# The last group of a grouped mixture-of-experts and attention kernel is run in two halves of two samples

### What does this kernel compute?

```python
def _L2_cond_ref(hidden_states, type_label, wi, wo, swi, swo, g1, g2):
    x = hidden_states
    s0 = _dense(x, swi[0], swo[0])          # relu(x @ wi) @ wo, F = 512
    s1 = _dense(x, swi[1], swo[1])
    h = jax.nn.relu(jnp.einsum('bsd,bdf->bsf', x, wi[type_label]))
    eo = jnp.einsum('bsf,bfd->bsd', h, wo[type_label])
    gate_in = jnp.concatenate([eo[:, 0], s0[:, 0], s1[:, 0]], axis=-1)
    w = jax.nn.softmax(jax.nn.relu(gate_in @ g1) @ g2, axis=-1)[:, :, None, None]
    return eo * w[:, 0] + s0 * w[:, 1] + s1 * w[:, 2]

def _L3_cond_ref(query, key, value, braak_embed, braak_stages):
    q = query + braak_embed[braak_stages][..., None]
    attn = jax.nn.softmax(jnp.einsum('bsd,btd->bst', q, key), axis=-1)
    return jnp.einsum('bst,btd->bsd', attn, value)

x = x + _L2_cond_ref(x, ...)
x = x + _L3_cond_ref(x, side, side, ...)
```

### Which lines change?

The last step of the pipeline (attention of group 6 beside the experts of group 7) is written anew as `halves`. It makes two passes over the 12 chunks, the first with samples 0 and 1, the second with samples 2 and 3, so it has 24 chunks of half the columns; the shared experts' matmuls have 256 columns in place of 512 and there are twice as many. Gate, mix, scores and softmax of the early half are put between the late half's chunks, on PE, ACT and DVE, together with the scores, softmax and attention of group 6, which now come at chunks 16 to 23 of 24. `back` transposes the early half's weights, attends it, and does the rest for samples 2 and 3 alone. The late half takes its x2 into the mix on DVE; the mix of both halves goes to a buffer of its own, `x3_last`. The early half's query is added on POOL. Some functions are given a range of samples (`gate1`, `gate2`, `gate3`, `shares` on DVE, `scores2` on PE) and otherwise stay as they are. In the diff, "..." also stands for deleted lines of the old `back` functions, which are in the listing above, and for the float32 matmuls of the selected expert, which are as before but over two samples.

```diff
+            return (fb, fb, hb[0], hb[1])[b] if last(g) else kb
+        def pv_bank(g, b):
+            return (fb, fb, hb[2], hb[3])[b] if last(g) else kb
+        def half_of(i):
+            return HALVES[i // CH]
+        def acc_last(i):
+            return ab[((NG - 1) * EX + i // FC) % 2]
...
-            step(fixed(NG - 2), fixed(NG - 1), None)
+            halves(fixed(NG - 2), fixed(NG - 1))
@@ block.gpsimd @@
+            def halves(gb_, gm):
+                step(gb_, gm, None)
+                pool.wait_ge(x3_sb, EX * GS * gm.n + EX * GS // 2)
...
+                nc.gpsimd.tensor_tensor(qt[:, HALVES[0], :], x3_last[:, HALVES[0], :], emb_in[gm.p][:, HALVES[0], :],
+                                        ALU.add).then_inc(qt_sb, 1)
@@ block.scalar @@
+            def hidden_last(g, i):
+                act.wait_ge(h_ps, CH * g.n + i + 1)
...
+                samples = half_of(i)
+                dst = h_sel[i % NH] if i % CH < FC else h_hi[i % NH][:].rearrange("p (b s) -> p b s", b=GS)
+                nc.scalar.activation(flat(dst, samples), flat(hb[i % NH], samples), ACT.Relu).then_inc(h_sb, 1)
+            def expert_out_last(g, i):
+                e, samples = i % CH // FC, half_of(i)
+                act.wait_ge(hid_used, CH * g.n + i + 1)
+                act.wait_ge(x3_sb, EX * GS * (g.n - 1) + GS * (e + 1))
+                nc.scalar.copy(eo[:, e, samples, :].rearrange("p b s -> p (b s)"),
+                               flat(acc_last(i), samples)).then_inc(eo_sb, 1)
+            def gate_last(g, q):
+                act.wait_ge(gsh_sb, g.n + 1 + q)
+                nc.scalar.activation(gexp[:, HALVES[q], :], gsh[:, HALVES[q], :], ACT.Exp).then_inc(gexp_sb, 1)
...
+            def halves(gb_, gm):
+                early, late = HALVES
+                for i in range(2 * CH):
+                    hidden_last(gm, i)
+                    if i == 1:
+                        gate(gb_)
+                    if i == 6:
+                        expert_out_last(gm, FC - 1)
+                    if i == 10:
+                        expert_out_last(gm, 2 * FC - 1)
+                    if i == 14:
+                        expert_out_last(gm, 3 * FC - 1)
+                    if i == 16:
+                        exp2(gb_, early)
+                    if i == 17:
+                        gate_last(gm, 0)
+                    if i == 18:
+                        expert_out_last(gm, 4 * FC - 1)
+                        exp2(gb_, late)
+                    if i == 21:
+                        copy_p2t(gb_)
+                        exp2(gm, early)
+                    if i == 22:
+                        expert_out_last(gm, 5 * FC - 1)
             def back(g):
...
+                early, late = HALVES
+                act.wait_ge(hid_used, CH * (g.n + 2))
+                e, acc = EX - 1, acc_last(2 * CH - 1)
+                nc.scalar.copy(eo[:, e, late, 0:1], acc[:, late, 0:1]).then_inc(token0_sb, 1)
+                copy_p2t(g, early)
+                nc.scalar.copy(eo[:, e, late, 1:], acc[:, late, 1:]).then_inc(eo_sb, 1)
+                gate_last(g, 1)
+                act.wait_ge(gw_sb, g.n + 2)
+                nc.scalar.activation(x3_last[:, 3, :], eo[:, 0, 3, :], ACT.Identity,
+                                     scale=gw[:, 3, 0:1]).then_inc(share0_sb, 1)
                 exp2(g, one(2))
                 exp2(g, one(3))
                 copy_p2t(g, one(2))
                 copy_p2t(g, one(3))
@@ block.vector @@
+            def hidden_low_last(g, i):
+                dve.wait_ge(h_sb, CH * g.n + i + 1)
+                cols = slice(half_of(i).start * S, half_of(i).stop * S)
+                nc.vector.scalar_tensor_tensor(out=h_lo[i % NH][:, cols], in0=flat(hb[i % NH], half_of(i)), scalar=0.0,
+                                               in1=h_hi[i % NH][:, cols].bitcast(F32), op0=ALU.max,
+                                               op1=ALU.subtract).then_inc(hl_sb, 1)
+            def shares_last(g, e):
+                for b in (0, 1):
+                    if e:
+                        dve.wait_ge(x3_sb, EX * GS * g.n + 2 * (e - 1) + b + 1)
+                    add_share_last(g, b, e, x3_last if e else x2t[g.p])
+            def add_share_last(g, b, e, to):
+                nc.vector.scalar_tensor_tensor(out=x3_last[:, b, :], in0=eo[:, e, b, :], scalar=gw[:, b, e:e + 1],
+                                               in1=to[:, b, :], op0=ALU.mult, op1=ALU.add).then_inc(x3_sb, 1)
...
+            def halves(gb_, gm):
+                early = HALVES[0]
+                for i in range(2 * CH):
+                    if i % CH >= FC:
+                        hidden_low_last(gm, i)
+                    if i == 0:
+                        gate1(gb_)
+                    if i == 2:
+                        gate2(gb_)
+                        gate3(gb_)
+                        shares(gb_, 0)
+                    if i == 6:
+                        shares(gb_, 1, early)
+                    if i == 8:
+                        shares(gb_, 1, HALVES[1])
+                    if i == 11:
+                        shares(gb_, 2)
+                    if i == 15:
+                        gate1(gm, early, fb)
+                    if i == 16:
+                        max2(gb_)
+                    if i == 17:
+                        gate2(gm, early, fb)
+                        gate3(gm, early)
+                    if i == 18:
+                        shares_last(gm, 0)
+                    if i == 19:
+                        shares_last(gm, 1)
+                        shares_last(gm, 2)
+                    if i == 20:
+                        norm2(gb_)
+                    if i == 21:
+                        max2(gm, early)
+                    if i == 22:
+                        norm2(gm, early)
+                result(gb_)
             def back(g):
...
+                early, late = HALVES
+                done = EX * GS * g.n + EX * GS // 2
+                gate1(g, late, kb, 1)
+                gate2(g, late, kb, 1)
+                gate3(g, late, 1)
+                dve.wait_ge(eo_sb, EX * (g.n + 2))
+                add_share_last(g, 2, 0, x2t[g.p])
+                for e in (1, 2):
+                    dve.wait_ge(x3_sb, done + e)
+                    add_share_last(g, 2, e, x3_last)
+                dve.wait_ge(share0_sb, 1)
+                add_share_last(g, 3, 1, x3_last)
+                dve.wait_ge(x3_sb, done + EX + 1)
+                add_share_last(g, 3, 2, x3_last)
                 max2(g, one(2))
+                result_last(g, early)
                 max2(g, one(3))
                 norm2(g, one(2))
                 norm2(g, one(3))
...
+                result_last(g, one(2))
+                result_last(g, one(3))
@@ block.tensor @@
+            def hid_last(g, i):
+                samples, c = half_of(i), i % CH
+                e, k = c // FC, c % FC
+                cols = slice(k * 128, (k + 1) * 128)
+                dst = hb[i % NH]
+                pe.wait_ge(h_sb, CH * g.n + i + 1 - NH)
+                if i < NH:
+                    pe.wait_ge(hl_sb, (CH - FC) * g.n + i + 1 - NH)
+                elif (i - NH) % CH >= FC:
+                    pe.wait_ge(hl_sb, (CH - FC) * (g.n + (i - NH) // CH) + (i - NH) % CH - FC + 1)
...
+                    x = slice(samples.start * S, samples.stop * S)
+                    nc.tensor.matmul(flat(dst, samples), swi_h[:, e - 1, cols], x2h[g.p][:, x], start=True, stop=False)
+                    nc.tensor.matmul(flat(dst, samples), swi_h[:, e - 1, cols], x2l[g.p][:, x], start=False, stop=False)
+                    m = nc.tensor.matmul(flat(dst, samples), swi_l[:, e - 1, cols], x2h[g.p][:, x],
+                                         start=False, stop=True)
+                m.then_inc(h_ps, 1)
+            def outp_last(g, i):
+                samples, c = half_of(i), i % CH
+                e, k = c // FC, c % FC
+                acc = acc_last(i)
+                if k == 0:
+                    pe.wait_ge(eo_sb, EX * g.n + i // FC - 1)
...
+                else:
+                    pe.wait_ge(hl_sb, (CH - FC) * (g.n + i // CH) + c - FC + 1)
+                    x = slice(samples.start * S, samples.stop * S)
+                    hh, hl = h_hi[i % NH][:, x], h_lo[i % NH][:, x]
+                    nc.tensor.matmul(flat(acc, samples), swo_h[:, e - 1, k, :], hh, start=k == 0, stop=False)
+                    nc.tensor.matmul(flat(acc, samples), swo_l[:, e - 1, k, :], hh, start=False, stop=False)
+                    m = nc.tensor.matmul(flat(acc, samples), swo_h[:, e - 1, k, :], hl, start=False, stop=k == FC - 1)
+                m.then_inc(hid_used, 1)
...
+            def gate1_last(g, q):
+                bank = (fb, kb)[q]
+                if q:
+                    pe.wait_ge(out_rdy, GS * (g.n + 1))
+                for e in range(EX):
+                    if q and e == EX - 1:
                         pe.wait_ge(token0_sb, 1)
```

(122 more changed lines are left out.)

117 lines of the change are left out of this document (31 added, 86 removed).

### Where does the old version spend its time?

How to read it: one execution, slowest core, us unless ns; L and a number is a source line. 1 busy time by engine, 2 the same in 40 slices (tenths; PEclk the granted TensorE clock), 3 DMA queues, 4 the chain that set the end, 5 groups by cost and what they waited for, 6 DMA issues and landing times.

```text
span 221.2 us, 5234 instructions
## 1 busy us (share of the span) xinstructions
PE 210.7 (95%) x1341; PEld 183.7 (83%) x1341; DVE 141.7 (64%) x494; ACT 126.8 (57%) x321; POOL 57.7 (26%) x94
## 2 busy tenths in 40 slices
PE   5979999999999999999999999999999999999944
PEld 1569888998899889998899889988899899987823
DVE  1716864886649763886658763886558672846383
ACT  2547654667556755667456755667457753556231
POOL 3404402332142302341242302341232302140020
PEclk9999999999999999999999999999999999999995
DMA  5799994603049801796049801894059401231101
GB/s 141 244 366 391 345 269 168 236 4 47 1 133 339 239 9 47 243 361 59 0 152 373 174 13 47 263 349 53 31 165 366 53 0 60 86 39 9 52 0 47
DMA packets 18065, 33.06 MB, mean 149 GB/s; under 512 B 2938, under 2 KB 3714, under 8 KB 18050
## 3 DMA queue, kind: packets, MB, share of 16 engines
q1 hardware_dynamic: 15856, 28.65, 36.2%
q0 software_dynamic: 2048, 4.20, 12.4%
q10 hardware_dynamic: 146, 0.03, 0.1%
HBM read 30.78 MB, written 2.10 MB: 149 GB/s over the span
## 4 chain that ended last, share of the span: by engine, by line
PE 94%; DVE 3%; issue 1%; ACT 1%; POOL 0%; ACTq 0%; DVEq 0%; POOLq 0%
PE hb L857 14%; PE ab L907 13%; PE ab L916 7%; PE ab L915 7%; PE ab L914 7%; PE hb L893 7%; PE hb L894 7%; PE hb L892 7%; PE kb L951 3%; PE kb L938 3%; PE fb L851 3%; PE fb L840 3%; PE kb L926 2%; PE kb L944 1%; PE fb L833 1%; PE ab L797 1%
## 5 line engine op out<-in xcount | busy, mean ns | idle before, releaser
L633 DVE SCALAR_TENSOR_TENSOR h_lo<-hb,h_hi 128x512 fp32r<-128x512 f32 x64 | 43.2, 687 | 20.8 <-ACT h_hi L422 20.1
L422 ACT ACTIVATE h_hi<-hb 128x512 fp32r<-128x512 f32 x64 | 36.9, 600 | 13.1 <-PE hb L894 11.8
L907 PEld LDWEIGHTS ab<-h_sel,wo_in 128*128 128x128 f32 x256 | 32.8, 191 | 2.1
L857 PE MATMUL hb<-x2t,wi_in 128*128 128x128 f32 x256 | 33.5, 280 | 0.3 <-DVE x2t L627 0.3
L907 PE MATMUL ab<-h_sel,wo_in 128*128 128x128 f32 x256 | 33.7, 275 | 0.0
L857 PEld LDWEIGHTS hb<-x2t,wi_in 128*128 128x128 f32 x256 | 31.0, 192 | 1.2 <-issue 0.5
L892 PE MATMUL hb<-x2h,swi_h 128*128 128x512 f32 x64 | 29.0, 453 | 0.0
L346 POOL TENSOR_TENSOR x2l<-x2t,x2h 128x512 fp32r<-128x512 f32 x8 | 10.5, 1314 | 70.3 <-ACT x2h L415 70.3
L914 PE MATMUL ab<-h_hi,swo_h 128*128 128x512 f32 x64 | 26.5, 415 | 0.0
L916 PE MATMUL ab<-h_lo,swo_h 128*128 128x512 f32 x64 | 25.4, 397 | 0.0
L915 PE MATMUL ab<-h_hi,swo_l 128*128 128x512 f32 x64 | 25.3, 396 | 0.0
(11 more groups left out here) (171 smaller groups left out, 360.8 us busy)
## 6 DMA issues: line engine op xcount, KB each, us to landing
wi_in<-in_wi SPq DMA_DIRECT2D x32, 256.0 KB, 4.2
wo_in<-in_wo SPq DMA_DIRECT2D x32, 256.0 KB, 5.4
x_in<-in_x SPq DMA_DIRECT2D x8, 256.0 KB, 5.9
wsub<-in_subj_wt POOLq DMA_DIRECT2D x32, 64.0 KB, 3.5
kt<-in_sidet SPq DMA_DIRECT2D x8, 256.0 KB, 5.6
side_in<-in_side SPq DMA_DIRECT2D x8, 256.0 KB, 5.8
emb_in<-in_embed POOLq DMA_DIRECT2D x32, 64.0 KB, 3.4
xt_in<-in_xt SPq DMA_DIRECT2D x7, 256.0 KB, 5.7
```

The lines of the kernel that those rows point to most:

```text
L422: nc.scalar.activation(dst, flat(hb[c % NH]), ACT.Relu).then_inc(h_sb, 1)
L633: nc.vector.scalar_tensor_tensor(out=h_lo[c % NH][:], in0=flat(hb[c % NH]), scalar=0.0, in1=h_hi[c % NH][:].bitcast(F32), op0=ALU.max, op1 ...
L857: m = nc.tensor.matmul(hb[k % NH][:, b, :], wi_in[g.p][:, b, k * 128:(k + 1) * 128], x2t[g.p][:, b, :], start=True, stop=True)
L907: m = nc.tensor.matmul(acc[:, b, :], wo_in[g.p][:, b, k, :], h_sel[c % NH][:, b, :], start=k == 0 and b == 0, stop=k == FC - 1, skip_group ...
```

### How fast was the old version?

| | before |
|---|---|
| time, median of 3 runs (range) | 222.66 us (222.33 to 222.75) |
| the profiled execution: its time, its span | 222.93 us, 221.2 us |
| TensorE matmuls busy | 210.7 us, 95% of the span |
| VectorE busy | 141.7 us, 64% |
| ScalarE busy | 126.8 us, 57% |
| GpSimd busy | 57.7 us, 26% |
| share of the chain of waits that ended last | PE 94%, DVE 3%, ACT 1%, issue 1% |
| DMA | 33.06 MB, 149 GB/s over the span |

### Did it help?

The edit cost 1.2% of the run time.

| | before | after |
|---|---|---|
| time, median (range) | 222.50 us (222.32 to 222.75, 4 runs) | 225.16 us (224.21 to 226.10, 4 runs) |
| ratio, 95% interval | | 1.0119 (1.0066 to 1.0171) |
| the profiled execution: time, span | 222.93 us, 221.2 us | 224.52 us, 222.7 us |
| PE, DVE, ACT busy | 210.7, 141.7, 126.8 us | 210.9, 142.9, 128.4 us |
| first hidden matmul of the last group starts | 185.30 us | 183.84 us |

A forecast was written before the change was run, and what follows sets the result against it. TensorE was taken to bound the kernel up to the last expert matmul, then a chain of small steps through DVE, ACT and PE. 0.8 + 1.2 + 5.2 - 3.4 = 3.8 us on 222.66 made 226.4, range 222.8 to 229.0.

The forecast's parts named there:

- The part behind the experts: From the last expert matmul to the last output add: chain falls from 11.8 us to about 8.4, 3.4 less.
- TensorE's added work: Last group's expert part: 0.8 us for more, narrower matmuls and 1.2 us for the early half's gate and scores.
- twice the number of half as wide matmuls: On PE in the last group: 48 matmuls of 512 columns become 96 of 256, an estimated 0.8 us more.
- The early half's gate and scores: On PE, in the late half of the last group: they add 1.2 us.
- The waits of TensorE: In the late half: PE stands still about 4 us at group 6's transposes and a further 1 us; summed as 5.2.
- relus that ACT's exponentials hold back: Late half, chunks 17 and 22: ACT's exponentials delay the relus, so PE stands still a further 1 us.
- The hold-back on chunk 17: ACT's exponentials hold back this chunk's relus; with chunk 22 it costs PE 1 us.
- That on chunk 22: ACT's exponentials hold back this chunk's relus; with chunk 17 it costs PE 1 us.
- The lower clock: The late half's stall may lower TensorE's clock (0.71 where PE was mostly idle); counted only in the range's upper end.
- the shares of the early half and the order on DVE: Late half: group 6's transposes wait for its normalization, which follows six shares on DVE; PE stands still about 4 us.

### Why was the prediction right, and what was mis-sized?

The forecast was 226.4 us in a range of 222.8 to 229.0, slower with a chance of 0.77; measured were 225.16 us against 222.50, 1.2% slower. The direction, the place and the mechanism (TensorE waits for VectorE's queue) were right; that the sum came near is partly luck, since two terms were off in opposite ways. The main cause of the outcome is that TensorE stood still for 3.2 us in the late half of the last group, 2.83 of them before group 6's transposes, whose input DVE made behind four shares of the early half, and then worked 3.5 us at a granted clock of 0.51, about half of full. With seven DVE operations left out ahead of those transposes (four shares of the early half and three of group 6's four normalizations, 1.8 us), and TensorE's work unchanged, the kernel took 222.38 us instead of 225.16, the wait fell to 1.11 us and the granted clock stayed at 1.00.

Term by term, from the first hidden matmul of the last group to the last output add in the two traces:

- The part behind the experts was to fall from 11.8 to 8.4 us, 3.4 less. It fell from 11.78 to 8.24, 3.5 less. Some 0.4 of this goes with the clock: in two kernels with the same steps behind the experts that part took 8.6 us, at a granted clock of 0.88 and 0.80 instead of 0.96.
- TensorE's added work was put at 2.0 us, 0.8 of it for twice the number of half as wide matmuls. It was about 1.4 to 1.6. The expert part grew by 6.42 us, 3.23 are waits and 1.58 the lower clock, which leaves 1.6. The early half's gate and scores take 1.2 us of that by the starts of their matmuls at a granted clock of 1.00 (0.59, 0.14 and four scores of 0.11), just as forecast. The 0.8 was too much. Matmuls of 512 columns start 0.235 us apart and those of 256 columns 0.118, so halving cost almost nothing; with only the two passes, and group 6's attention spread so that nothing waits, the expert part took 22.19 us instead of 22.01.
- The waits of TensorE were put at 4 us before the transposes and 1 us for relus that ACT's exponentials hold back (the sum has 5.2 for the two, 0.2 more than it names). They were 2.83 and 0.40. This is the term that was mis-sized. DVE's operations were priced by their lengths, but follow each other faster: a low part of 0.42 us was followed 0.34 us later, and four shares took 1.05 us together (203.54 to 204.59), 0.26 each where 0.36 was put. Over the five low parts and six shares ahead of the transposes that is about 0.9 us, an estimate from these distances; the rest of the 1.2 us is not accounted for. The hold-back on chunk 17 came: its low part, the early half's gate behind it and chunk 18's low part behind that on DVE were all late, and TensorE waited 0.40 us for the last of them. That on chunk 22 did not reach TensorE, which had other matmuls to do.
- The lower clock was named, but only for the upper end of the range. It belongs into the likeliest case: after the 2.83 us without a matmul the granted clock was 0.51 for 3.5 us, where the same matmuls took 3.58 us instead of the 2.00 they took when twelve matmuls of zeros filled the stall. That is 1.6 us. The two errors nearly cancel, and that is the lucky part: 4.8 us of waits and clock measured, 5.2 of waits forecast.
- Sum: 1.6 + 3.2 + 1.6 - 3.5 = 2.9 us in the traces, 2.7 in the times, 3.8 forecast.

Not all of the stall is due to the early half's work. The forecast blamed the shares of the early half and the order on DVE. But with the early half's gate, mix and attention put back behind the experts, TensorE still waited 1.50 us at the same place and the kernel took 224.34 us. The change had also moved group 6's own scores to chunk 16 of 24 and left five half-sized chunks up to its transposes (before, four whole ones), for a maximum, four exponentials and four normalizations with relus between them. When, in the kernel with the two passes alone, these were spread over chunks 15 to 22, the wait vanished and the kernel took 223.08 us. So the stall has two layers: about 1.5 us from group 6's chain being placed too close, and about 1.3 us on top of it from the early half's work in the same queue, with which the fall of the clock came. With only group 6's normalization put ahead of the early half's last shares and the early half's scores two chunks later, the kernel took 224.27 us; the wait went from 2.83 to 1.29 us, but 1.2 us of waits for low parts appeared later, behind the early half's exponentials on ACT.

The Trainium skill, in "TensorE: Matmul & The Clock Gate", section "HAM oscillation — how this bites in real kernels", warns that waits between groups of matmuls throttle the engine, so that the next group starts at half rate. The traces agree for the wait of 2.83 us (0.51 behind it), and show no fall for waits of 1.50, 1.29 and 1.11 us (1.00 behind each). The length of the last wait does not decide alone: behind the experts, with waits before it too, TensorE waited 2.31 us for group 7's first normalization both in the kernel before and in that with the two passes alone, and the granted clock over the matmuls right behind it was 0.90 and 0.50.

What stays open: with the stall filled by twelve matmuls of zeros the kernel was 0.86 us faster in one trace and 0.5 in the medians (224.66 us, whose interval overlaps with that of the changed kernel), so how much of the 1.6 us of clock reaches the end is known only roughly. Whether the full change, with group 6 spread over more chunks, would beat the kernel before was not tried.

### What carries over to other kernels?

When work is moved from an idle tail to a place beside a busy engine, add up not only that engine's load but the chain of the helpers in their own order: what stands in their queues ahead of the result that the busy engine needs next, counted in units of its work per chunk. Halving the chunks halves the time that a distance in chunks gives to such a chain: group 6's had four whole chunks before, five halves were too few, and seven were enough. And price a stall of some 3 us of TensorE at more than its length, since the matmuls behind it may run at the lower clock; filled with idle matmuls it cost 0.9 us less in one trace here, and 0.5 less in the medians, which the noise does not set apart.

### What did the runs show of the hardware that was not expected?

At the granted clock of 1.00 float32r matmuls with a new weight each start 0.118 us apart at 256 columns and 0.235 us apart at 512, so in these traces narrower ones lose nothing down to 256. At 0.51 the ones of 256 columns start 0.21 us apart.

The start of the last group varied from 183.29 to 185.38 us over the seven traces, though no kernel changes anything before it. In the trace before, the first wide product of group 1 (`kb<-xt_in,pack`) took 1.92 us, in the one after 1.04, and the first wait for input took 1.04 and 0.44 us. Why the same product takes so unequal a time the traces don't show: the granted clock reads 1.00 in both up to there. The Trainium skill, in "TensorE: Matmul & The Clock Gate", section "What's actually happening", says that how many of a kernel's first matmuls run at the lower clock varies from run to run; that would fit, but no row here shows it. For differences of 1 us it paid to measure inside the trace, from a mark behind this part.
